# Later groups of the MoE scatter, and a longer landing rule in its final gather

### What does this kernel compute?

```python
topi = jax.lax.top_k(masked, TOPK)[1]                      # (T, 4)
weights = jnp.take_along_axis(scores, topi, axis=1) * ROUTE_SCALE
combine = jnp.zeros((T, E), xt.dtype).at[jnp.arange(T)[:, None], topi].add(weights)
h = jax.nn.silu(jnp.einsum('td,eid->eti', xt, W1)) * jnp.einsum('td,eid->eti', xt, W3)
expert_out = jnp.einsum('eti,edi->etd', h, W2)
y = jnp.einsum('etd,te->td', expert_out, combine)
z = jax.nn.silu(xt @ Ws1.T) * (xt @ Ws3.T) @ Ws2.T
return (y + z).reshape(B, S, D)
```

### What does the change do?

The scatter groups 1 to 14 each wait for one TensorE tile more than before; group 0 and group 15 wait as before. In the gather, groups 4 to 7 now also wait until the group before them has landed, as groups 1 to 3 did already. No work is added or removed.

```diff
@@ scatter
             for t in range(NT):
                 if t == XR:
                     pool.wait_ge(rt_slots, 2)
-                pool.wait_ge(mm1, 2 + t + 1)
+                pool.wait_ge(mm1, 2 + (min(t + 2, NT) if t else 1))
                 pool.wait_ge(scat_loaded[t % XR], 16 * (t // XR + 1))
                 if t >= 2:
                     pool.wait_ge(scattered[(t - 2) % XR], 16 * TOPK * ((t - 2) // XR + 1))
@@ gather
             for t in range(NT):
-                if 1 <= t < GR:
-                    pool.wait_ge(gathered[t - 1], 16 * TOPK)
+                if 1 <= t < 2 * GR:
+                    pool.wait_ge(gathered[(t - 1) % GR], 16 * TOPK * ((t - 1) // GR + 1))
                 if t >= GR:
                     pool.wait_ge(mm1, 2 + NT + NR + t - 2)
                     pool.wait_ge(comb, TOPK * (t - GR + 1))
```

### Where does the old version spend its time?

One profiled execution on the slowest core, in us unless ns is written; L12 is line 12 of the kernel. 1 busy time (PEld: TensorE's weight loads), 2 busy tenths in 40 slices (PEclk: granted clock), 3 DMA queues, 4 the chain that ended last, 5 costly groups with the idle time before them and its releaser, 6 DMA issues.

```text
span 966.7 us, 19001 instructions
## 1 busy us (share of the span) xinstructions
PE 933.7 (97%) x5222; PEld 830.2 (86%) x5223; DVE 518.7 (54%) x1026; ACT 333.0 (34%) x711; POOL 484.2 (50%) x345
## 2 busy tenths in 40 slices
PE   7999998899899989999999999999999999999998
PEld 5767886688789978999999999999999999989887
DVE  5646776898886543333333333333333333349896
ACT  4555553444224222333332333333233333232221
POOL 1126777672276672235535553555555505137760
PEclk9999999999999999999999999999999999999999
DMA  6749994664688747254435555434555522389972
GB/s 211 253 150 397 391 377 146 232 199 134 206 279 273 242 170 262 88 175 162 167 98 179 179 179 176 159 97 170 179 179 179 175 81 78 99 216 268 273 210 84
DMA packets 120645, 187.84 MB, mean 194 GB/s; under 512 B 13600, under 2 KB 71072, under 8 KB 117920
## 3 DMA queue, kind: packets, MB, share of 16 engines
q1 hardware_dynamic: 106704, 107.96, 34.6%
q0 software_dynamic: 13904, 79.44, 23.8%
HBM read 111.85 MB, written 75.50 MB: 194 GB/s over the span
## 4 chain that ended last, share of the span: by engine, by line
PE 79%; DVE 10%; issue 4%; DMA 3%; ACT 2%; POOL 1%; SPq 0%; DVEq 0%; ACTq 0%
PE ps L1047 14%; PE ps L1049 13%; PE ps L1048 13%; PE ps L1099 7%; PE ps L1101 7%; PE ps L1100 7%; PE ps L873 4%; DVE res L1597 2%; PE ps L892 2%; DMA xg<-xslot_d 2%; PE ps L894 1%; PE ps L893 1%; PE ps L914 1%; PE ps L923 1%; DVE st L1317 1%
## 5 line engine op out<-in xcount | busy, mean ns | idle before, releaser
L1047 PE MATMUL ps<-whi,xhi 128*128 (+1 forms) x896 | 299.1, 334 | 0.7 <-issue 0.4
L1049 PE MATMUL ps<-whi,xlo 128*128 (+1 forms) x896 | 289.2, 323 | 0.0
L1048 PE MATMUL ps<-wlo,xhi 128*128 (+1 forms) x896 | 289.0, 323 | 0.0
L1047 PEld LDWEIGHTS ps<-whi,xhi 128*128 128x128 f32 x896 | 169.0, 189 | 1.6 <-issue 1.0
L1048 PEld LDWEIGHTS ps<-wlo,xhi 128*128 128x128 f32 x896 | 169.7, 189 | 0.0
L1049 PEld LDWEIGHTS ps<-whi,xlo 128*128 128x128 f32 x896 | 168.6, 188 | 0.0
L783 ACT ACTIVATE sg<-ps 128x352 f32<-128x352 f32 x112 | 52.0, 465 | 302.0 <-PE ps L1049 302.0
L1344 DVE TENSOR_TENSOR hx<-ps,sg 128x352 f32<-128x352 f32 x112 | 58.6, 523 | 177.6 <-ACT sg L783 177.6
L1366 DVE TENSOR_TENSOR hlo<-ps,hhi 128x384 fp32r<-128x384 f32 x112 | 62.3, 556 | 167.1 <-ACT hhi L826 167.0
L527 POOL CAST whi<-raw 128x2816 fp32r<-128x2816 f32 x16 | 40.6, 2535 | 216.8 <-PE ps L1049 216.8
L1099 PE MATMUL ps<-whi,hhi 128*128 (+1 forms) x333 | 132.2, 397 | 3.3 <-DVE hlo L1366 3.3
(11 more groups left out here) (187 smaller groups left out, 1406.9 us busy)
## 6 DMA issues: line engine op xcount, KB each, us to landing
raw<-wexp_in POOLq DMA_DIRECT2D x18, 2176.0 KB, 9.7
xslot_d<-zero SPq DMA_DIRECT2D x10, 2048.0 KB, 21.7
xg<-xslot_d SPq DMA_DIRECT2D x320, 64.0 KB
yslot_d<-ysb SPq DMA_DIRECT2D x80, 256.0 KB, 2.1
xg<-xn_d SPq DMA_DIRECT2D x128, 64.0 KB
xq<-x_in SPq DMA_DIRECT2D x16, 256.0 KB, 3.3
gate_d<-gate_out SPq DMA_DIRECT2D x16, 256.0 KB, 2.5
yslot_d<-zero SPq DMA_DIRECT2D x2, 2048.0 KB, 18.5
```

Of the source, the lines that this page charges most:

```text
L1047: pe.matmul(ps[:, 2 + m, 0:INTER], xh, wh, start=(k == 0), stop=False)
L1048: pe.matmul(ps[:, 2 + m, 0:INTER], xh, wl, start=False, stop=False)
L1049: mm = pe.matmul(ps[:, 2 + m, 0:INTER], xl, wh, start=False, stop=(k == KT - 1))
```

### How long did it take before?

| | |
|---|---|
| median of 3 runs | 970.63 us (970.35 to 970.74) |
| profiled execution, its time / its span | 968.24 us / 966.7 us |
| busy: PE, DVE, ACT, POOL | 97%, 54%, 34%, 50% |
| chain that ended last | PE 79%, DVE 10%, issue 4%, DMA 3% |
| PE busy between 350 and 380 us | 27.33 of 30 us |
| PE busy between 860 and 890, 890 and 920 us | 28.58, 29.44 of 30 us |
| DVE busy in these two | 23.08, 27.30 of 30 us |
| DMA share in these two | 0.90, 0.95 |
| last scatter group of GpSimd | starts at 348.94 us |
| gather groups of GpSimd | 842.13 to 943.9 us |

### Faster or slower?

Run time went up by 1.2%.

The kernel became slower: 983.07 us median (979.0 to 985.14, 7 runs) against 970.56 us (969.31 to 973.27, 8 runs), a ratio of 1.0125 with the interval 1.0105 to 1.0144, or about 12 us. The profiled execution after took 983.39 us, its span is 981.8 us against 966.7 us before.

What follows compares the result with a forecast made beforehand. TensorE, busy 97% of the span, was taken as the bound, so a wait costs only where it starves TensorE's feed. 970.6 + 8.5 (gather) + 1 (scatter) = 980 us, range 974.0 to 985.5.

Steps and rivals of the forecast that it cites:

- The pace of the tied groups: Gather groups 4 to 7 would start every 9.4 us instead of 5.03, the last landing near 917.5 us.
- The lateness reaches TensorE: Third phase: nearly all lateness of VectorE's combines would pass to TensorE, with one or two microseconds absorbed.
- The groups from 8 on: Gather groups 8 to 15 would go on at 5.03 us against 5.8 wanted and add nothing.
- The size of the gather's term: Gather groups 4 to 7 waiting for landings would cost 8.5 us.
- the upper case: Gather landings averaging 4.7 us would bring group 7 some 12 us late.
- The scatter, 1 us lost: Scatter's later end: about 2 us lost at the first slot tile, perhaps 1 us less stall at 385.03; together about 1.
- The way to the other side: Fewer transfers in flight shorten landings, groups never late, stall at 385 gone: about 968 us; chance of faster 0.07.

### Why was the prediction right, and where it was mis-sized?

The main cause of the measured loss of 12 us (ratio 1.0125): groups 4 to 7 of the gather each wait until the group ahead has landed. With this part of the change alone the kernel took 981.8 us (ratio 1.0119), with the scatter's part alone 970.08 us (ratio 1.0001). The forecast was 980.0 us, 9.4 us slower. Its direction and its mechanism held; the size came out short by 3.1 us.

- **The pace of the tied groups: right.** The prediction said that a group costs its issue plus a bare landing, 9.4 us instead of 5.03, with starts at 880, 889, 899 and 908 us and the last landing near 917.5. Less the 2.25 us by which that execution already ran late there, the starts were 880.6, 890.6, 899.2 and 908.0, and the combine that waited for the last group started at 916.8. The Trainium skill, "DMA: Bandwidth & Descriptors", section "Anatomy of one DMA — SWDGE (gpsimd) path", puts the cost of a DMA issued by GpSimd at a fixed 2.0 us, mostly completion, plus bytes over bandwidth, which would be an estimated 2.6 us for one 256 KB gather. Here the gathers of groups 4 to 7 took 3.3 to 5.6 us from issue to landing, four to a group and beside other transfers, so the trace has more than the page's formula, and the measurement decides.
- **The lateness reaches TensorE: right.** The prediction said that nearly all of it would, with one or two microseconds absorbed. VectorE takes combines and TensorE's operands in one order; three combines waited 3.63, 3.35 and 4.47 us, and TensorE stood still behind them for up to 6.67 us. Of these 11.45 us some 1.3 us were absorbed (from tile 5 to tile 7 of the third phase the lag, by which the same instruction starts later than before the change, grew by 10.2 us). The groups from 8 on were forecast to add nothing; they were issued every 5.2 us or so, VectorE wants one every 5.8 us, and no combine waited for them.
- **The size of the gather's term, 8.5 us: too small.** This is the term that was mis-sized. It measured 11.5 us by the medians of the gather's part alone, and 12.9 us in the trace of the whole change. The prediction had worked out a last group that is 12 us late, or 6 us if landings take 3.5 us, and took a value between the two without a reason for it. GpSimd's waits for landings averaged 4.5 us for groups 4 to 7, near the 4.7 us of the upper case, and the waits of VectorE made 10.2 us of lag, which is the 12 us less the one or two absorbed. The remaining 2.7 us are a cost that the prediction left out: while TensorE stood still its granted clock fell from 1.00 to 0.50 (1.2 GHz), and of the 24 matmuls of 352 columns that followed, 18 started 0.29 us apart instead of 0.16. The Trainium skill, "TensorE: Matmul & The Clock Gate", section "What's actually happening", has the idle array at 1.2 GHz and the busy one at 2.4 GHz; the trace agrees, with those two levels around this stop.
- **The scatter, 1 us lost: a small miss.** The prediction had the last scatter group some 5 us later, 2 us lost at the first slot tile that depends on it, and 1 us won back at a later stall. The split did move by 5.1 us and that slot tile was waited for (2.64 us). But this wait set the tiles back by 0.2 us and not 2, since VectorE had been idle for 2.68 us at the same place. The later stall of 4.10 us became one of 2.94 us, one slot tile further on. Together the two came to nothing: with the scatter's part alone the ratio was 1.0001 (0.9988 to 1.0014).
- **The way to the other side,** that fewer transfers in flight shorten the landings so much that no group is late, did not come about. A part of it did: the 16 gathers of groups 4 to 7 landed a median of 4.3 us after their issue, against 5.3 us before, where a group was issued while the one ahead was still in flight (4.4 us with the gather's part alone, 4.9 us with the scatter's alone). A microsecond or half of one is little beside the 3.7 to 5.5 us for which GpSimd now stands between groups.

Two further runs show that it is the bare landing and not the wait as such. With the same four waits moved to the group two before, the kernel took 970.16 us (ratio 1.0003): a group takes about 5 us to issue, the landing hid behind that, and GpSimd idled 0.3 us ahead of each of these groups. With only groups 4 and 5 waiting for the one just before, it took 973.07 us (ratio 1.0020), the ring's lead covering the most of it; with groups 4 to 6, 977.2 us (ratio 1.0083). The first two tied groups together cost some 2 us, the next two some 10. How these divide between the third and the fourth stays open: 6 and 3.5 us by the medians, 2.2 and 8.1 us by the traces.

The 2.7 us of the clock are read from one trace (2.2 us in the one with the gather's part alone) and agree with the spacing of the matmuls there; no run isolates them. The run with groups 4 to 6 had no fall of the clock in its profiled execution, at 973.62 us, but its other executions took 977 to 978 us, and what they lost isn't shown.

### What carries over to other kernels?

Before a ring of transfers is tied to landings, compare its period when it is serialised (issue plus bare landing) with the consumer's period, and multiply the shortfall by the number of tied groups, less the lead. Here that is 9.4 less 5.8 us, four times, less some 2 us by which group 3 had landed before it was wanted: the 12 us of lateness. If an order is wanted, wait for the transfer two back, where its landing is covered by the issue of the one between, as it was here. A consumer that shares an in-order engine with TensorE's operands passes nearly all of its wait on (here 10.2 of 11.45 us), and a standstill that long can also cost TensorE its clock for the next tile.

### What did the runs show of the hardware that had not been expected?

- TensorE's granted clock fell during a standstill of 6.67 us (7.08 us in the run with the gather's part alone) and came back about 6 us after work had resumed (between 4 and 5 us in that run). The stop of 2.10 us in the profiled execution with groups 4 to 6 left it at 1.00.
- With one group of gathers out instead of two, the gathers of groups 4 to 7 landed only 1.0 us sooner (0.5 us in the two runs with one part of the change each), while the DMA share in 890 to 920 us fell from 0.95 to 0.66. The issues view gives the count and the median us from issue to landing, before (875.5 to 895.7 us) and after (882.5 to 915.5 us):

```profile
raw<-yslot_d,sloti POOLq DMA_INDIRECT x16, 5.3
raw<-yslot_d,sloti POOLq DMA_INDIRECT x16, 4.3
```

- Executions of one kernel differ ahead of anything that the change touches: of the 15.1 us between the two profiled spans 2.57 us were there before the first scatter, so spans of single executions overstate this change, and the ratio of the medians is to be used.
